# Whole-unit V projection and a reordered opening in a gated cross-attention block

### Which function is being tuned?

```python
def _L0_xattn_ref(q, k, v, W_q, b_q, W_k, b_k, W_v, b_v, W_o, b_o):
    qh = _split_heads(q @ W_q + b_q)
    kh = _split_heads(k @ W_k + b_k)
    vh = _split_heads(v @ W_v + b_v)
    scores = jnp.einsum('bhqd,bhkd->bhqk', qh, kh) / jnp.sqrt(jnp.asarray(D_K, qh.dtype))
    probs = jax.nn.softmax(scores, axis=-1)
    ctx = jnp.einsum('bhqk,bhkd->bhqd', probs, vh)
    ...
    return out @ W_o + b_o

x = x + jnp.tanh(g_xattn[0]) * _L0_xattn_ref(_layernorm(x, axis=-1), ctx_1024, ctx_1024, ...)
x = x + jnp.tanh(g_ffn[0]) * _L0_ffn_ref(_layernorm(x, axis=-1), ...)
# _L0_ffn_ref: argmax of softmax gates over 8 experts; gelu(x W1[e] + b1[e]) W2[e] + b2[e], times the gate
```

### What was edited?

For each unit of a chunk, V is now one matmul of 128 tokens by 128 features in place of four of 64 by 64. The bank then holds both sequences one above the other, and four ScalarE copies of 64 partitions by 256 elements, in place of two of 64 by 512, put them where the two copies put them before. From the second chunk on TensorE turns the normalized x ahead of the context. In the opening the context is copied before W_q and the biases are permuted, and TensorE does K's projection ahead of the small bias matmuls. VectorE prepares the gate weights two slots sooner, GpSimd clears the third V buffer in its preamble, and one small ScalarE copy is a slot later.

```diff
@@ GpSimd, preamble
             nc.gpsimd.tensor_tensor(nrm[:, 1:2], nrm[:, 0:1], nrm[:, 3:4], ALU.pow).then_inc(nrm_ok, 1)
+            nc.gpsimd.memset(V[2][:, :, :, :], 0.0).then_inc(zero_p, 1)
             pool.wait_ge(tgbo_ok, 1)
...
-                if s == 2:
-                    nc.gpsimd.memset(V[2][:, :, :, :], 0.0).then_inc(zero_p, 1)
@@ ScalarE, preamble: wq and the biases move behind turned_context(0)
-            for w, wp in ((wk, wkp), (wq, wqp)):
...
+            permuted(wk, wkp)
...
                 if k == 0:
                     turned_context(0)
+                    permuted(wq, wqp)
+                    permuted_biases()
                     bias_columns()
                     keys(0)
@@ ScalarE, V
-                    for p in range(2):
-                        r = slice(S * p, S * p + S)
-                        i = nc.scalar.activation(V[s % 3][r, :, :, DK * p:DK * p + DK].rearrange("p u h d -> p (u h) d"),
-                                                 m1[r, :].rearrange("p (a d) -> p a d", d=DK), ACT.Copy)
+                    for b in range(2):
+                        for p in range(2):
+                            i = nc.scalar.activation(V[s % 3][S * p:S * p + S, :, 8 * b:8 * b + 8, DK * p:DK * p + DK],
+                                                     m1[S * b:S * b + S, :].rearrange("k (u p h d) -> k p u h d", u=CU, p=2, d=DK)[:, p],
+                                                     ACT.Copy)
                     i.then_inc(v_ok, 1)
...
-                if k == 9:
+                if k == 10:
                     output_logits()
@@ VectorE
                 if k == 1:
+                    gate_weights()
                     make_masks()
                 if k == 2:
                     bias_row()
-                if k == 3:
-                    gate_weights()
@@ TensorE
+            def context(s):
+                pe.wait_ge(c_in[s % 2], 16 * (s // 2 + 1))
+                if s >= 1:
+                    pe.wait_ge(v_ok, s)
+                for u in range(CU):
+                    i = nc.tensor.transpose(m1[:, P * u:P * u + P], C[s % 2][:, u, :], ident[:, :])
+                i.then_inc(cT_ps, 1)
...
             def keys(s):
                 pe.wait_ge(cT_sb, s + 1)
                 if s == 0:
-                    pe.wait_ge(perm_ok, 2)
+                    pe.wait_ge(perm_ok, 1)
...
                 if j == 0 and s < NC:
-                    pe.wait_ge(c_in[s % 2], 16 * (s // 2 + 1))
-                    if s >= 1:
-                        pe.wait_ge(v_ok, s)
-                    for u in range(CU):
-                        i = nc.tensor.transpose(m1[:, P * u:P * u + P], C[s % 2][:, u, :], ident[:, :])
-                    i.then_inc(cT_ps, 1)
                     if s == 0:
+                        context(0)
+                        keys(0)
                         setup_attention()
-                        keys(0)
                     pe.wait_ge(xn_ok, s + 1)
                     if s >= 1:
                         pe.wait_ge(qf_ok, s)
                     for u in range(CU):
                         i = nc.tensor.transpose(m0[:, P * u:P * u + P], xn[:, u, :], ident[:, :])
                     i.then_inc(xT_ps, 1)
+                    if s >= 1:
+                        context(s)
...
                 if j == 2 and s < NC:
                     pe.wait_ge(xT_sb, s + 1)
+                    if s == 0:
+                        pe.wait_ge(perm_ok, 2)
...
                     for u in range(CU):
-                        for b in range(2):
-                            for p in range(2):
-                                i = nc.tensor.matmul(m1[S * p:S * p + S, D * u + S * b:D * u + S * b + S],
-                                                     cT[:, P * u + S * b:P * u + S * b + S], wv[:, p, :], start=True, stop=True,
-                                                     skip_group_check=True)
+                        i = nc.tensor.matmul(m1[:, D * u:D * u + D], cT[:, P * u:P * u + P],
+                                             wv[:, :, :].rearrange("k p c -> k (p c)"), start=True, stop=True,
+                                             skip_group_check=True)
                     i.then_inc(v_ps, 1)
```

More of the change, by code:

```diff
@@ L483, in _, with permuted, permuted_biases @@
             act.wait_ge(qk_in, 16 * NQK)
-            for w, wp in ((wk, wkp), (wq, wqp)):
+            def permuted(w, wp):
                 nc.scalar.activation(wp[:, :].rearrange("p (t d i) -> p t d i", t=RT, d=DK),
                                      w[:, :].rearrange("p (t i d) -> p t d i", t=RT, d=DK), ACT.Copy).then_inc(perm_ok, 1)
[L487 to L490, removed]
+            def permuted_biases():
+                for i in range(2):
+                    b_ = nc.scalar.activation(browp[:, i, :].rearrange("o (t d i) -> o t d i", t=RT, d=DK),
+                                              brow[:, i, :].rearrange("o (t i d) -> o t d i", t=RT, d=DK), ACT.Copy)
+                b_.then_inc(brow_ok, 1)
+            permuted(wk, wkp)
             def bias_columns():
```

### Where does the old version spend its time?

One profiled execution on the slowest core, in us unless ns is written; L12 is line 12 of the kernel. 1 busy time (PEld: TensorE's weight loads), 2 busy tenths in 40 slices (PEclk: granted clock), 3 DMA queues, 4 the chain that ended last, 5 costly groups with the idle time before them and its releaser, 6 DMA issues. The chain is left out here.

```text
span 472.3 us, 17163 instructions
## 1 busy us (share of the span) xinstructions
PE 375.6 (80%) x6653; PEld 285.4 (60%) x6653; DVE 298.0 (63%) x883; ACT 244.8 (52%) x605; POOL 265.9 (56%) x349
## 2 busy tenths in 40 slices
PE   4879999998978988888877667575948778787881
PEld 2556777776756666566654546454737666666671
DVE  6857888888838777868743528264636554546541
ACT  5447888877837767766762514143513333333330
POOL 5548564468656747865853342617554555555553
PEclk9969999999988999999995958688878999999986
DMA  5432344332131221221110100131123222222100
GB/s 127 137 122 71 115 106 110 98 97 89 53 106 49 78 82 58 84 69 39 49 51 32 38 33 8 52 96 51 48 92 97 85 82 74 77 84 67 43 32 9
DMA packets 47164, 34.13 MB, mean 72 GB/s; under 512 B 9800, under 2 KB 42955, under 8 KB 47083
## 3 DMA queue, kind: packets, MB, share of 16 engines
q1 hardware_dynamic: 42440, 23.90, 18.1%
q0 software_dynamic: 4352, 9.00, 5.5%
q10 hardware_dynamic: 292, 0.13, 0.1%
HBM read 17.13 MB, written 10.04 MB: 58 GB/s over the span
## 5 line engine op out<-in xcount | busy, mean ns | idle before, releaser
L932 DVE TENSOR_REDUCE mx<-sc 128x8 f32<-128x512 f32 x128 | 82.2, 684 | 35.3 <-PE sc L1089 26.2
L471 POOL DMA_INDIRECT out<-fo,rr x71 | 69.6, 980 | 61.6 <-DVE fo L1004 47.7
L938 DVE RECIPROCAL rec<-pv 128x128 f32<-128x128 f32 x64 | 61.1, 955 | 44.6 <-remote 23.6
L399 POOL DMA_INDIRECT records<-XR,pos x64 | 63.2, 987 | 23.5 <-issue 16.9
L572 ACT ACTIVATE PT<-sc 128x512 f32<-128x512 f32 x64 | 38.2, 596 | 67.3 <-issue 22.2
L1152 PE MATMUL pv<-PT,kz 128*32 128x128 f32 x1024 | 47.1, 289 | 17.8 <-DVE XR L944 12.0
L643 ACT ACTIVATE fxT<-sc 128x128 f32<-128x128 f32 x71 | 19.6, 277 | 75.7 <-PE sc L1267 32.7
L441 POOL TENSOR_TENSOR MD<-mS,imask 128x256 bf16<-128x256 bf16 x16 | 9.7, 608 | 77.4 <-ACT mS L619 77.4
L1159 PE MATMUL pv<-PT,V 128*32 128x64 f32 x2048 | 47.1, 226 | 6.1 <-issue 6.1
L1079 PE MATMUL sc<-Qd,kT 32*128 32x128 f32 x1024 | 47.2, 285 | 4.2 <-issue 4.2
L1285 PE MATMUL m<-w,fgT 128*128 x284 | 49.7, 299 | 0.0
(11 more groups left out here) (210 smaller groups left out, 761.7 us busy)
## 6 DMA issues: line engine op xcount, KB each, us to landing
rr<-records SPq DMA_DIRECT2D x71, 72.0 KB
XC<-in_x SPq DMA_DIRECT2D x16, 256.0 KB, 4.1
C<-in_ctx SPq DMA_DIRECT2D x16, 256.0 KB
Qd<-Qf SPq DMA_DIRECT2D x64, 64.0 KB
Kd<-kb SPq DMA_DIRECT2D x64, 32.0 KB
w<-in_L_ffn_W SPq DMA_DIRECT2D x16, 128.0 KB, 2.8
out<-fo,rr POOLq DMA_INDIRECT x71
w1l<-in_L_ffn_W SPq DMA_DIRECT2D x8, 128.0 KB, 3.2
```

The lines of the kernel that those rows point to most:

```text
L399: nc.gpsimd.indirect_dma_start(out=records, out_offset=bass.IndirectOffsetOnAxis(ap=pos[:, u:u + 1], axis=0), in_=XR[:, u, :], in_offset=N ...
L471: nc.gpsimd.indirect_dma_start(out=out_rows, out_offset=bass.IndirectOffsetOnAxis(ap=rr[q][:, R_ID:R_ID + 1].bitcast(U32), axis=0), in_=fo ...
L932: nc.vector.tensor_reduce(mx[c % 2][:, t:t + 2, HI * u:HI * u + HI], sc[:, t:t + 2, 0:256].rearrange("p t (i k) -> p t i k", i=HI), AX_X, ...
L938: nc.vector.reciprocal(rec[:, :], pv[:, P:2 * P]).then_inc(rec_ok, 1)
```

### How long did it take before?

| | before |
|---|---|
| median of 3 runs | 475.05 us (470.73 to 478.06) |
| the profiled execution, its time / its span | 474.05 us / 472.3 us |
| granted TensorE clock, mean | 0.915 |
| TensorE busy | 375.6 us (80%) |
| VectorE busy | 298.0 us (63%) |
| GpSimd busy | 265.9 us (56%) |
| ScalarE busy | 244.8 us (52%) |
| instructions | 17163 |

### Faster or slower?

The kernel now needs 0.84% more time.

The changed kernel takes 479.53 us (median of 15 runs, 474.69 to 482.90) beside 475.49 us of the kernel before (470.73 to 478.69); the ratio is 1.0084, 95% interval 1.0048 to 1.0119. The profiled execution took 478.86 us, with a span of 477.1 us beside 472.3 us. The ratios leave out disturbed, slower executions (three of the kernel after, five of the twelve of `swap_only` and eleven of the 23 of the kernel before beside it), and the traces of `rest_only` and `swap_only`, the only two with x ahead and V's old copies, are of such executions.

A forecast was written before the change was run, and what follows sets the result against it. Attention slots were taken as paced by a loop of VectorE maxima, ScalarE exponentials and TensorE scores. Opening gains, less the later K bias, summed to about -2.5 us: 472.5 us, within 467.5 to 477.5.

The forecast's parts named there:

- V's matmuls: TensorE in attention slots: old halves already ran side by side, so no gain, between -0.1 and +0.1 us a chunk.
- Four copies instead of two: ScalarE: 1.44 instead of 1.19 us, 0.25 us more a chunk, mostly in idle time; counted as 0 to 1 us.
- x fills the 1.02 us in which TensorE waited for V's copies: Opening: x's transposes fill TensorE's idle time, met twice, before it turned the context; up to -2 us.
- Gate weights sooner: VectorE: last step, 1.16 us just ahead of the first maxima, moves to where VectorE has time; -1 us.
- Third V buffer cleared early: GpSimd: clearing the buffer early frees the engine for a moment; perhaps -0.5 us.
- Bias matmuls behind K: Opening, TensorE: bias matmuls (1.01 us) follow K's projection, so the first K bias comes about 1 us later; +1 us.
- The sum: Whole kernel: all terms together about -2.5 us, half a per cent, within the spread of the runs before.
- 768 TensorE instructions fewer: TensorE: fewer instructions may spare a little idle time at issue; no size given.
- The rival: Four ScalarE copies hold up the next slot's exponentials in every chunk; with the later opening 479 us; no separate chance given.

The follow-up runs named there:

- swap_only: Kernel before with only x turned ahead of the context on TensorE from the second chunk on; ratio 1.0005 (0.9967 to 1.0043) to the kernel before.
- rest_only: Changed kernel with V's old matmuls and two copies put back, new opening and order kept; ratio 1.0135 (1.0061 to 1.0209) to the kernel before.

### Why the prediction missed

The forecast was 472.5 us, 2.5 us faster than before, in a range of 467.5 to 477.5; the kernel takes 479.5 us, 0.84% slower (0.48 to 1.19%).

The main cause of the measured outcome, as the traces show it, is the new order, x turned ahead of the context, in the slots in which GpSimd sends records (indirect DMAs that scatter the rows of routed tokens, from unit 24 on). A slot is counted here from VectorE's reciprocal of one unit to that of the next; the slots meant are those in which TensorE turns a chunk, one in four. The new order moves ScalarE's copies, by them GpSimd's mask product and the first send, against TensorE's value matmuls. In the slot behind unit 41 the send starts 2.55 instead of 2.75 us after the reciprocal, and the last value matmul ends 0.87 instead of 0.46 us after that start; in one slot it was only the matmul, at half clock, that came later. In four of six such slots VectorE and ScalarE then wait until the third send is out or on its way: 6.3 to 7.1 us (once 5.7) instead of 4.1 to 4.4 (once 4.8). Between units 26 and 50 that is 110.4 us instead of 101.7. All five traces with the new order and sends left where they fell took 109.3 to 115.0 us there; all four without it in those slots took 101.7 to 103.4 us; and with the new order kept but ScalarE given two useless copies a chunk that delay the sends by 0.4 us, the stretch took 102.1 us and the kernel as long as before (ratio 0.9996, 0.9961 to 1.0031).

Step by step:

- **V's matmuls: no gain on TensorE, within 0.1 us a chunk.** Right: 2.08 us instead of 1.98 in the second chunk, with K's projection just ahead as slow in both. The old form streamed 1,024 columns in 1.98 us, and K's projection streams 512 in 2.08 us, so its halves ran side by side. The Trainium skill, page "TensorEngine Tiling (Array Packing)", section "When to Use Tiling", has a left side of 64 columns allow twofold column tiling; this trace agrees.
- **Four copies instead of two: 0.25 us more a chunk, mostly hidden.** Mis-sized: 1.54 us instead of 1.19, 0.35 us more; the price was that of a copy of the same size that took 0.36 us, and these take 0.378 each. ScalarE is busy 4.0 us longer. With V's new form alone, units 26 to 50 took 1.2 us more than before, near the 0 to 1 us that was counted for the whole kernel.
- **x fills the 1.02 us in which TensorE waited for V's copies: up to -2 us in the opening.** The idle time did fall to 0.32 us, but this is the step that failed: the order was priced only where TensorE idled. In every later chunk it also changes when ScalarE's copies end, and by them GpSimd's product and sends. That path was in the code and in the trace, and was not followed; it costs 8.7 us between units 26 and 50.
- **Gate weights sooner: -1 us.** The step itself shrank as forecast, 1.16 to 0.22 us; the GpSimd addition of 1.26 us that had stood beside it now comes after. But VectorE's other early steps moved behind it, and the first maxima came no sooner.
- **Third V buffer cleared early: perhaps -0.5 us.** Wrong in sign by this trace; no run changed it alone. GpSimd's clearing, 13.83 to 15.62 us, now lies beside the normalization of the second chunk, which grew from 0.91 to 2.96 us on VectorE, and the first maxima came at 19.49 instead of 18.21 us. The Trainium skill, page "SBUF — State Buffer", section "Who interferes with whom", has one pair of ports that VectorE shares with GpSimd, which VectorE's scalar operations can need too; its section "SBUF: two separate sides" has the first to start hold it for its whole instruction. This trace agrees: the normalization ends 0.66 us after the clearing, and is longer by 2.05 us where the clearing takes 1.79.
- **Bias matmuls behind K: +1 us.** Right: the first K bias came at 10.72 instead of 9.54 us.
- **The sum, about -2.5 us.** It took the "up to 2 us" in full and left out the 0 to 1 us of the copies; with them it is -2.5 to -1.5 us. The trace after is ahead by 0.95 us at unit 0 and 0.7 us from unit 4 on, and not all of that need be the change: other kernels with its first chunk reached unit 0 between 37.9 and 43.0 us, this one at 40.5.
- **768 TensorE instructions fewer may spare idle time.** No effect seen: with the matmuls cut up as before and everything else of the change the kernel took 1.0174 times as long as the one before, and with 128 tiny instructions put ahead, which move the points at which TensorE fetches its program, the same slots were long.
- **The rival: the four copies hold up every chunk, 479 us.** Its time was hit by luck, its mechanism was not: from unit 4 to unit 25 the traces keep step to 0.1 us with the four copies in every chunk.

Of the 8.7 us lost, the trace gives 1.7 us back in units 50 to 63 and 1.8 us in the expert work; with the opening's gain and small differences the spans differ by 4.8 us, and the runs by 4.0.

The traces and the times of whole executions do not agree everywhere, and two things stay open.

V's new form alone measured 1.0126 (1.0063 to 1.0189), and with the context first in every chunk the changed kernel measured 1.0102 (1.0040 to 1.0164); their traces show 1.2 and 1.7 us (0.3 to 0.4%) between units 26 and 50. The rest is not placed, as the kernel before was not traced on those chips. Against a large cost of V's form stands the kernel with the two useless copies: it has that form in every chunk and measured 0.9996. Ratios from different chips differ, too: the changed kernel measured 1.0084 on one, and with the 128 tiny instructions, which are next to no work, 1.0166 on another, where V's form alone measured 1.0126. Openings also differ by more than the code explains: kernels with the same first chunk reached unit 0 between 37.9 us (mean granted clock 1.00 in the first 41 us) and 43.0 us (0.79).

And the shares don't add: x ahead alone measured 1.0005 (0.9967 to 1.0043), though its trace lost 12.6 us in the stretch and was 4.6 us ahead at unit 0. So it is shown that the order makes the long slots, and that delaying the mask product and the sends behind it removes them and the loss of the whole kernel. That the order is the larger part of the 4.0 us is argued from this and from the traces; the exact shares of the order and of V's form are not shown.

### What carries over to other kernels?

Swapping two short steps on one engine moves the start of everything that hangs behind them on other engines. Before pricing the idle time that it fills, follow each product of the swapped steps to the next engine and ask what will now start sooner, and beside what. Mark a repeated step (here each unit's reciprocal) in both traces and subtract: a constant distance clears a stretch at once, and a jump names the slot to look at. Have the kernel before traced on the same chip as the variant, or the marks don't explain the ratio. And if timing alone is the suspect, add useless work that delays the suspected start: a kernel that gets faster by doing more can't have been slow from its amount of work.

### What did the hardware show that was not expected?

- Around GpSimd's indirect sends (1.0 us each, 0.3 us apart) VectorE and ScalarE start late on results that TensorE's records show as done. In the slot behind unit 41 VectorE's reciprocal starts 0.91 us after the last value matmul before and 3.54 us after it in the changed kernel, where it is 0.04 us in many slots without a turned chunk. In the changed kernel TensorE itself issues single instructions 0.7 us apart with no wait in the program there (at 215.01, 215.72 and 216.42 us). All three resume within 0.2 us of one another. Up to unit 20, ahead of the sends, the reciprocal never starts over 0.5 us late in any of the ten traces, though TensorE itself once paused for 2.2 us there. What goes with a long slot is not how soon the send starts but its distance to the matmul's end: with V's matmuls cut into 64 by 64 blocks and the new order one send started at 2.75 us as before, the matmul ended 0.67 us after that start, and the slot took 6.99 us. In the ten traces the distance is at most 0.49 us in the 38 slots of 4.1 to 5.0 us, and at least 0.59 us in the 20 slots of 5.7 to 8.4 us. What lies between a send and the signals of TensorE was not tested.
- After the stretch with the long slots begins, the granted clock is at half speed (1.2 of 2.4 GHz) more often: its mean over units 26 to 50 is 0.98 before, 0.92 after and 1.00 with the two useless copies. The 6.96 us slot behind unit 41 ran at full clock, and with 128 tiny instructions put ahead the stretch took 110.8 us at 0.97. So the lower clock is not what makes the slots long; what it adds in single slots was not separated.
- A ScalarE copy of 64 partitions by 256 elements takes 378 ns, one by 512 takes 592 ns: halving the width saves 36%, so two halves cost 164 ns more than one whole.
